# Four graph layers for 32 graphs: five graphs in flight instead of four, and the third layer's neighbour rows through device memory instead of TensorE

### What is the reference?

```python
def leaky(v): return where(v >= 0, v, 0.2 * v)

h = max(layernorm(x), 0)                      # layer 1: one head
Wh = h @ W0;  e = leaky(Wh @ a1 [:, None] + Wh @ a2 [None, :])
x = x + leaky(softmax(where(adj > 0, e, -9e15), axis=1) @ Wh)

h = max(layernorm(x), 0)                      # layer 2: 8 heads of 32
q, k, v = heads(h @ Wq), heads(h @ Wk), heads(h @ Wv)
attn = softmax(where(adj, q @ k.T / sqrt(32), -inf), axis=-1)
x = x + max(attn @ v, 0) @ Wo

h = max(layernorm(x), 0)                      # layer 3: two GAT layers
def gat_layer(h, W, a_src, a_dst, bias):      # 4 heads of 128, then 1 of 256
    xl = (h @ W).reshape(B, N, H, F)
    asrc, adst = einsum('bnhf,hf->bnh', xl, a_src), einsum('bnhf,hf->bnh', xl, a_dst)
    e = leaky(asrc[:, :, None, :] + adst[:, None, :, :])
    attn = softmax(where(mask[..., None], e, -1e9), axis=1)
    return einsum('bsdh,bshf->bdhf', attn, xl) + bias
x = x + gat_layer(elu(gat_layer(h, W1, ...)), W2, ...)

h = max(layernorm(x), 0)                      # layer 4: one head
scores = leaky((h @ w_src)[:, :, None] + (h @ w_dst)[:, None, :] + b)
x = x + softmax(where(adj + eye == 0, -inf, scores), axis=-1) @ h
```

### What does the change do?

- There are five slots instead of four, so graph g waits for graph g - 5. To make room, buffers are shared: `hn` is `val`; `val2` is the whole of the new `qkT`, which holds q and k before; `adj_in` is its half for k; the setup buffers lie in the last slot's `z` and `pT`.
- The eight transposes of a graph that spread the third layer's neighbour terms of four heads (rwa0, rwa1), and their two PSUM banks, are gone. ScalarE's queue writes the terms (128 x 2 x 4 values, 4 KB) to device memory (wr2), waits for that write, and begins a transfer that reads them back into all 128 partitions (br2, 512 KB in SBUF); VectorE reads its row there with a stride of four values.
- All tables of planned times are new, those of SyncE's loads and stores included, which before were in a fixed order; a load of adj now waits for the second use of its buffer by TensorE. The idle transposes number 231 instead of 312 and stand elsewhere.
- `ev2_1` waits for `z2_0`, since the spread terms share the buffer that it fills.

The diff, cut to its core (tables of times and renamings are left out):

```diff
-    SLOTS = range(4)
+    SLOTS = range(5)
...
-        a0_bc = sb("a0_bc", [P, 2, D])
-        att1_bc = sb("att1_bc", [P, 2, HEADS2, F2])
-        att2_bc = sb("att2_bc", [P, 2, D])
-        products = sb("products", [P, CH * 2 * D])
...
-        adj_in = per_slot("adj_in", [P, T, N], i32)
...
-        hn = per_slot("hn", [P, T, D + 4])
...
-        val2 = per_slot("val2", [P, T, FH])
...
-        qT = per_slot("qT", [P, C, N])
-        kT = per_slot("kT", [P, C, N])
+        qkT = per_slot("qkT", [P, 2, C, N])
...
+        hn = val
         oT = hT
+        val2 = [q[:].rearrange("p t c n -> p t (c n)") for q in qkT]
+        adj_in = [q[:, 1].bitcast(i32) for q in qkT]
+        qT, kT = [q[:, 0] for q in qkT], [q[:, 1] for q in qkT]
+        terms = [m[:, 2:4].rearrange("p h t n -> p (h t n)") for m in pT]
         e = [[m[:, h:h + 2].rearrange("p h t n -> p (h t n)")[:, 0:2 * N] for h in (0, 2)] for m in z]
         junk = [m[:, 2:4].rearrange("p h t n -> p (h t) n") for m in z]
         h1T = [m[:].rearrange("p (k a) t n -> p k a t n", a=2)[:, :, 0] for m in pT]
 
+
+        products = z[-1][:].rearrange("p h t n -> p (h t n)")
+        a0_bc, att2_bc = pT[-1][:, 0], pT[-1][:, 1]
+        att1_bc = pT[-1][:, 2:4].rearrange("p i t n -> p i (t n)").rearrange("p i (h f) -> p i h f", h=HEADS2)
...
         TIMES = {
...
-                ("hT1", 130.62), ("k", 138.16), ("q", 138.3), ("S0", 140.19), ("tz0", 144.94), ("S1", 148.55),
...
-                ("ouE", 129.16), ("hTE1", 136.47), ("kE", 138.18), ("qE", 138.32), ("xn1", 140.23), ("xn0", 140.31),
...
+                ("hT1", 467.03), ("k", 468.99), ("q", 469.46), ("S0", 474.35), ("tz0", 484.2), ("S1", 489.83),
...
+                ("ouE", 464.74), ("hTE1", 468.97), ("kE", 473.59), ("qE", 474.33), ("xn0", 478.81), ("xn1", 482.05),
...
         }
...
         SPARE_TURNS = {
-            ("mt", 0): 50, ("pj0", 0): 4, ("rw0", 0): 4, ("ou0", 0): 30, ("hT1", 0): 14, ("k", 0): 4, ("S0", 0): 6,
-            ("S1", 0): 4, ("tz0", 0): 16, ("tz2", 0): 13, ("hT2", 0): 8, ("tz1", 1): 18,
-            ("s2_1", 30): 12, ("hT2", 31): 7, ("tz2_1", 31): 36, ("tz2_0", 31): 14, ("tz2b", 31): 22, ("ou3", 31): 4,
-            ("rw4", 31): 20, ("tz3b", 31): 22, ("ou4", 31): 4,
+            ("hT0", 0): 50, ("ou0", 1): 9, ("hT1", 0): 9, ("tz0", 0): 9, ("tz1", 0): 3, ("rw3", 29): 46,
+            ("tz2b", 29): 4, ("ou3", 29): 3, ("pj3", 30): 50, ("tz2_0", 31): 6, ("tz3b", 30): 5, ("rw4", 31): 28,
+            ("tz3b", 31): 9,
         }
...
-            "xl0": ((TWO, "xv0"),), "xl1": ((TWO, "xv1"),), "rwa0": ((ONE, "z2_0"),), "rwa1": ((ONE, "z2_1"),),
+            "xl0": ((TWO, "xv0"),), "xl1": ((TWO, "xv1"),),
...
 
-        ONCE = ("col0", "col1", "col2")
+        TRANSFERS = ("wr2", "br2")
+        ONCE = ("col0", "col1", "col2", "lwv", "lwo", "lw1", "lw2")
         nth = {name: n for n, name in enumerate(name for who in TIMES for name, _ in TIMES[who])}
         tau = {name: time for who in TIMES for name, time in TIMES[who]}
...
+        passing = nc.dram_tensor("passing", [len(SLOTS), N * HEADS2], fp32, kind="Internal").ap()
...
             def load_adj(g):
                 s = g % len(SLOTS)
                 if g >= len(SLOTS):
-                    sp.wait_ge(pool_steps[s], at["masks", g - len(SLOTS)])
-                sp.dma_start(adj_in[s][:], adj_v[g]).then_inc(adj_loaded[s], 16)
+                    sp.wait_ge(pe_steps[s], at["s2_0", g - len(SLOTS)])
+                    sp.wait_ge(pe_steps[s], at["s2_1", g - len(SLOTS)])
+                sp.dma_start(adj_in[s], adj_v[g]).then_inc(adj_loaded[s], 16)
...
-            weight(wq_sb[:], wq, qkvo_in)
-            weight(wk_sb[:], wk, qkvo_in)
-            load_x(2)
-            load_adj(2)
-            weight(wv_sb[:], wv, qkvo_in)
-            weight(wo_sb[:], wo, qkvo_in)
-            load_x(3)
-            load_adj(3)
-            for half in range(2):
-                weight(w1_sb[:, :, half, 0:D], w1[:, half * D:(half + 1) * D], w1_in)
-            weight(w2_sb[:, :, 0:D], w2, w2_in)
-            for g in range(G):
+            weight(wq_sb[:], wq, qk_in)
+            weight(wk_sb[:], wk, qk_in)
+
+            for name, g in turns("SP"):
                 s = g % len(SLOTS)
-                if g + len(SLOTS) < G:
-                    load_adj(g + len(SLOTS))
-                    load_x(g + len(SLOTS))
-                sp.wait_ge(dve_steps[s], at["ad4", g])
-                sp.dma_start(out_v[g], x_run[s][:]).then_inc(stored[s], 16)
+                if name == "lwv":
+                    weight(wv_sb[:], wv, v_in)
+                elif name == "lwo":
+                    weight(wo_sb[:], wo, o_in)
+                elif name == "lw1":
+                    for half in range(2):
+                        weight(w1_sb[:, :, half, 0:D], w1[:, half * D:(half + 1) * D], w1_in)
+                elif name == "lw2":
+                    weight(w2_sb[:, :, 0:D], w2, w2_in)
+                elif name == "aj":
+                    load_adj(g)
+                elif name == "xi":
+                    load_x(g)
+                elif name == "store":
+                    sp.wait_ge(dve_steps[s], at["ad4", g])
+                    sp.dma_start(out_v[g], x_run[s][:]).then_inc(stored[s], 16)
...
-                elif name in ("rwa0", "rwa1"):
-                    pe.wait_ge(dve_steps[s], at["xv0", g])
-                    pe.wait_ge(dve_steps[s], at["xv1", g])
-                    for i in range(2):
-                        h = 2 * int(name[-1]) + i
-                        done = spread(b, i, lambda t: cols[s][:, t, 0, h:h + 1])
...
+                if name == "wr2":
+                    act.wait_ge(dve_steps[s], at["xv0", g])
+                    act.wait_ge(dve_steps[s], at["xv1", g])
+                    engine.dma_start(passing[s].rearrange("(t p h) -> p t h", p=P, h=HEADS2), cols[s][:, :, 0, :]).then_inc(
+                        passed_out[s], 16)
+                elif name == "br2":
+                    act.wait_ge(passed_out[s], 16 * (g // len(SLOTS) + 1))
+                    engine.dma_start(terms[s], passing[s].partition_broadcast(P)).then_inc(passed_in[s], 16)
...
                 elif name in ("ev2_0", "ev2_1"):
                     act.wait_ge(pe_steps[s], at[f"tz2_{name[-1]}", g])
+                    if name == "ev2_1":
+                        act.wait_ge(dve_steps[s], at["z2_0", g])
                     made = fn(rows(pT[s], 2 * int(name[-1]), 2), both(f"tz2_{name[-1]}", g), ACT.Copy)
...
-                made.then_inc(act_steps[s], 1)
+                if name not in TRANSFERS:
+                    made.then_inc(act_steps[s], 1)
...
                 elif name in ("z0", "z3"):
                     if name == "z0":
                         dve.wait_ge(act_steps[s], at["mtE", g])
+                        if g == SLOTS[-1]:
+                            dve.wait_ge(columns_made, 3)
...
                 elif name in ("z2_0", "z2_1"):
                     n = int(name[-1])
                     dve.wait_ge(pool_steps[s], at["dt", g])
-                    dve.wait_ge(pe_steps[s], at[f"rwa{n}", g])
-                    scores(s, lambda h: halves(bank(f"rwa{n}", g))[:, h % 2, :], mask_t[s], (2 * n, 2 * n + 1),
-                           cols[s][:, :, 1, 2 * n:2 * n + 2])
+                    dve.wait_ge(passed_in[s], 16 * (g // len(SLOTS) + 1))
+                    scores(s, lambda h: terms[s].rearrange("p (n h) -> p h n", h=HEADS2)[:, h], mask_t[s], (2 * n, 2 * n + 1), cols[s][:, :, 1, 2 * n:2 * n + 2])
...
                 elif name in ("ev2_0", "ev2_1"):
+                    if name == "ev2_1":
+                        dve.wait_ge(dve_steps[s], at["z2_0", g])
                     dve.wait_ge(pe_steps[s], at[f"tz2_{name[-1]}", g])
                     made = v.tensor_copy(rows(pT[s], 2 * int(name[-1]), 2), both(f"tz2_{name[-1]}", g))
```

More of the change, by code:

```diff
@@ L118, in four_graph_layers @@
         TIMES = {
[27 rows of a table removed]
-        }
-        START = (0.0, 40.91, 81.6, 122.38, 163.12, 203.92, 244.6, 285.3, 326.03, 366.69, 407.38, 448.19, 488.85,
-            529.56, 570.26, 610.97, 651.69, 692.39, 733.1, 773.84, 814.48, 855.25, 895.89, 936.56, 977.21, 1018.07,
-            1058.7, 1099.35, 1139.98, 1180.78, 1221.5, 1261.91)
[29 rows of a table added]
+        }
+        START = (0.0, 38.38, 77.3, 115.92, 154.1, 193.01, 231.45, 270.05, 308.72, 347.24, 385.85, 424.45, 463.05,
+            501.6, 540.19, 578.74, 617.34, 655.98, 694.51, 733.07, 771.7, 810.23, 848.84, 887.42, 925.9, 964.69,
+            1002.97, 1041.6, 1080.07, 1118.39, 1157.13, 1195.77)
         OWN = {
[96 rows of a table removed]
[125 rows of a table added]
         }
         SPARE_TURNS = {
[4 rows of a table removed]
+            ("hT0", 0): 50, ("ou0", 1): 9, ("hT1", 0): 9, ("tz0", 0): 9, ("tz1", 0): 3, ("rw3", 29): 46,
+            ("tz2b", 29): 4, ("ou3", 29): 3, ("pj3", 30): 50, ("tz2_0", 31): 6, ("tz3b", 30): 5, ("rw4", 31): 28,
+            ("tz3b", 31): 9,
         }
```

(71 more changed lines are left out.)

### Where does the old version spend its time?

How to read it: one execution, slowest core, us unless ns; L and a number is a source line. 1 busy time by engine, 2 the same in 40 slices (tenths; PEclk the granted TensorE clock), 3 DMA queues, 4 the chain that set the end, 5 groups by cost and what they waited for, 6 DMA issues and landing times.

```text
span 1357.6 us, 26997 instructions
## 1 busy us (share of the span) xinstructions
PE 1298.3 (96%) x8696; PEld 1062.6 (78%) x8696; DVE 935.8 (69%) x3896; ACT 1017.8 (75%) x2785; POOL 858.5 (63%) x1873
## 2 busy tenths in 40 slices
PE   6889999999999999999999999999999999999987
PEld 5677778788887888878878888787878878777776
DVE  3456676677777777777777777777777777777664
ACT  1578777788777778877777887777887777788752
POOL 4556666676766666666667676666767666676551
PEclk9999999999999999999999999999999999999999
DMA  6000000000000000000000000000000000000000
GB/s 198 1 1 1 25 24 1 25 25 25 25 24 1 25 25 25 24 24 25 1 24 25 25 25 25 18 7 25 25 25 25 24 8 18 25 24 9 1 0 32
DMA packets 30270, 30.97 MB, mean 23 GB/s; under 512 B 1969, under 2 KB 29745, under 8 KB 30129
## 3 DMA queue, kind: packets, MB, share of 16 engines
q1 hardware_dynamic: 28544, 27.53, 6.5%
q10 hardware_dynamic: 1584, 1.71, 0.5%
HBM read 20.84 MB, written 8.39 MB: 22 GB/s over the span
## 4 chain that ended last, share of the span: by engine, by line
PE 83%; ACT 9%; DVE 3%; issue 2%; POOL 2%; DMA 1%; SPq 0%; POOLq 0%; DVEq 0%
PE ps L501 14%; PE ps L513 11%; PE ps L604 9%; PE ps L631 8%; PE ps L563 8%; PE ps L622 8%; PE ps L520 6%; PE ps L592 5%; PE ps L576 5%; PE ps L555 4%; PE ps L507 3%; ACT z L728 2%; PE ps L541 2%; ACT z L658 2%; ACT hT L686 2%
## 5 line engine op out<-in xcount | busy, mean ns | idle before, releaser
L430 POOL TENSOR_SCALAR z<-z,rec 128x256 f32<-128x256 f32 x768 | 355.2, 483 | 129.3 <-DVE rec L878 98.0
L734 ACT ACTIVATE z<-z,neg_max 128x256 f32<-128x256 f32 x512 | 254.1, 501 | 15.5 <-DVE neg_max L867 14.0
L867 DVE CUSTOM_DVE_ANT_0 z<-ps,mask_n 128x256 f32<-128x256 f32 x512 | 186.2, 419 | 97.3 <-PE ps L576 90.4
L501 PE MATMUL ps<-ident,z 128*128 128x128 f32 x1792 | 236.1, 275 | 9.6 <-POOL z L430 8.0
L501 PEld LDWEIGHTS ps<-ident,z 128*128 128x128 f32 x1792 | 200.8, 141 | 43.3 <-POOL z L430 16.1
L802 DVE CUSTOM_DVE_ANT_0 z<-ps,mask_t 128x256 f32<-128x256 f32 x384 | 141.2, 418 | 26.6 <-PE ps L507 24.3
L658 ACT ACTIVATE z<-z,cols 128x256 f32<-128x256 f32 x320 | 137.6, 497 | 12.2 <-DVE neg_max L809 9.9
L722 ACT ACTIVATE pT<-ps 128x1024 f32<-128x1024 f32 x128 | 129.0, 1010 | 8.8 <-PE ps L501 7.4
L728 ACT ACTIVATE z<-z,neg_max 128x256 f32<-128x256 f32 x256 | 126.5, 496 | 1.1
L413 POOL TENSOR_SCALAR var_eps<-mean_var 128x2 f32<-128x2 f32 x128 | 24.8, 194 | 156.6 <-DVE mean_var L834 151.4
L604 PE MATMUL ps<-w_sb,hT 128*128 128x260 f32 x512 | 120.7, 389 | 0.6 <-ACT hT L686 0.6
(11 more groups left out here) (90 smaller groups left out, 2798.8 us busy)
## 6 DMA issues: line engine op xcount, KB each, us to landing
x_in<-in_x SPq DMA_DIRECT2D x32, 256.0 KB, 3.2
adj_in<-in_adj SPq DMA_DIRECT2D x32, 256.0 KB, 3.0
out<-x_run SPq DMA_DIRECT2D x32, 256.0 KB, 2.2
w_sb<-in_L_gnn_W SPq DMA_DIRECT2D x3, 256.0 KB, 7.9
w_sb<-in_L_gnn_W SPq DMA_DIRECT2D x1, 512.0 KB, 7.5
a_bc<-in_L_gnn_a ACTq DMA_DIRECT2D x2, 128.0 KB, 4.8
att_bc<-in_L_gnn_att_src ACTq DMA_DIRECT2D x1, 256.0 KB, 6.3
att_bc<-in_L_gnn_att_dst ACTq DMA_DIRECT2D x1, 256.0 KB, 8.4
```

The lines of the kernel that those rows point to most:

```text
L430: made = op.tensor_scalar(z[s][:, h % 4, t, :], z[s][:, h % 4, t, :], factor(h, t), 0.0, ALU.mult, ALU.add)
L501: done = tr(halves(b)[:, m, t * P:(t + 1) * P], z[s][:, h % 4, t, m * P:(m + 1) * P], ident[:])
L734: made = fn(z[s][:, h % 4, t, :], z[s][:, h % 4, t, :], ACT.Exp, scale=-1.0, bias=neg_max1[s][:, h, t:t + 1], accum_out=sum1[s][:, h, t:t ...
L867: made = v.tensor_tensor_reduce(out=z[s][:, j, t, :], in0=halves(bank(f"S{f}", g, j))[:, t, :], in1=mask_n[s][:, t, :], scale=-1.0, scalar ...
```

### How fast was the old version?

| | |
|---|---|
| time, median of 3 runs | 1360.37 us (1357.9 to 1361.15) |
| profiled execution: time, span | 1359.31 us, 1357.6 us |
| TensorE busy (matmuls) | 1298.3 us, 96% |
| ScalarE busy | 1017.8 us, 75% |
| VectorE busy | 935.8 us, 69% |
| GpSimd busy | 858.5 us, 63% |
| chain that ended last | TensorE 83%, ScalarE 9%, VectorE 3%, issue 2%, GpSimd 2%, DMA 1% |
| granted TensorE clock | full in every slice |
| TensorE in 40 slices, tenths | 6889999999999999999999999999999999999987 |

### What did the forecast say?

TensorE was taken to bound the steady part, at 39.91 us a graph. From 1360 us, 34 and 29 came off and 5 was added, giving 1302; some 4 us slower filling and draining made it 1306 us, range 1286 to 1330.

### What happened to the run time?

Slower: a run takes 1.7% more time than it did.

With the change the kernel takes 1382.62 us (median of 4 runs, 1380.51 to 1383.99), against 1359.42 us before: a ratio of 1.0169, with a 95% interval of 1.0148 to 1.019. It is slower by 23 us, 1.7%: little, but clear of the noise, where 1306 us was forecast. The span of the profiled execution is 1379.7 us.

A forecast was written before the change was run, and what follows sets the result against it.

The forecast's parts named there:

- The step that failed: ScalarE, two transfers per graph: a stall of 2 us, over 4 us to spare, late evictions costing 0.15 us a graph, 5 us.
- slower filling and draining: Start and end of the kernel: a deeper pipeline may fill and drain some 4 us more slowly.
- The transposes: TensorE's chain of waits: removing two bursts of four spreading transposes saves 1.06 us a graph, 34 us in all.
- the fifth graph: TensorE's waits for ScalarE's evictions: more work to choose from wins back 0.9 of 1.22 us a graph, some 29 us.
- The forecast's two gains: TensorE's chain: 34 us from the spreading transposes taken off, and some 29 us from the fifth graph.
- I count no change: VectorE: it keeps its instructions, reading the row from SBUF, so no change in time was counted.
- The way to the other side: ScalarE: transfers and stall take 5 us a graph, ScalarE sets the order, period 40.2 us, about 1370 us; slower: chance 0.06.

### Why was the prediction wrong?

**The main cause: ScalarE's one fixed order of work was made to carry the two transfers.** With the same transfers begun by SyncE at the same planned places the kernel took 1293.12 us instead of 1382.62: 89.5 us, where the prediction had put 5 us. That is far more than the 23 us by which the change is slower, and without it the change is 4.9% faster than the kernel before.

**The step that failed** is the one that priced ScalarE's stall. It took the busy time of ScalarE, 31.7 us of a graph's 39.9, saw over 4 us to spare, and let a stall of 2 us vanish in them but for 0.15 us. The landing was sized rightly: the write lands after 1.8 us in the median. The standstill around it was longer, 3.2 us on average, as ScalarE also waited for VectorE to copy the terms and then began the transfer back. The larger mistake is the step that let the spare time of a whole graph absorb it. ScalarE takes its steps in a fixed order, and directly behind the wait stood an eviction that TensorE needed. With ScalarE made to wait for the landing at that place and nothing else (SyncE beginning both transfers) the time rose from 1293.1 to 1334.8 us (by 39.5 us when each is compared with the kernel before as timed in the same turns), and the pace of the middle, from the write of graph 4 to that of graph 26, from 37.86 to 39.62 us a graph, with ScalarE busy 76% of the span. ScalarE's standstill there was 2.9 us each time. With the write alone begun by ScalarE it was 1.3 us, and the pace stayed at 37.85 us. So some 1.3 us could be absorbed, not 4, and what went beyond was lost nearly one for one: 36.9 us more of standing, 39.0 us more of time. In the changed kernel's page the same shows as 69.1 us that ScalarE waited for the write ahead of that eviction, and 25.0 us that TensorE waited for the eviction. The Trainium skill, page "DMA: Bandwidth & Descriptors", section "Two DMAs through the same engine are not ordered", says to make the issuing engine wait for the first transfer's semaphore before it issues one that depends on it. No run here leaves that wait out; what the runs show is that making ScalarE do it costs some 40 us.

**A second cost was not in the prediction at all.** ScalarE's queue began the write only when ScalarE had come to it in its order. With only the write begun by ScalarE, and the transfer back by SyncE, the kernel took 1334.75 us, 41.6 us above 1293.1 (39.4 us by the comparison in the same turns), and no part of it in the middle (37.85 us a graph). In six graphs at the start and the end the write began 5.8 to 14.6 us after its data were ready, behind exponentials and evictions that stood ahead of it; the write with SyncE began within 0.1 us. VectorE waited 37.1 us in seven places at the ends for the rows, against 2.1 us. The prediction added 4 us for slower filling and draining; this is ten times that. The two costs alone make 83 (or 79) of the 89.5 us; the rest was not taken apart.

**The transposes were on the chain, but dearer in the forecast.** It took 1.06 us a graph, 34 us, from the pieces of the chain. Eight idle transposes a graph, put back into the kernel of 1293.1 us, cost 21.8 us, 0.68 us a graph (19.6 us by the comparison in the same turns), for 27.0 us more of busy time. So part of a transposing burst fell into time that TensorE had idle, and a piece of the chain is not what its removal gives. What VectorE's waits for these rows and the two PSUM banks cost in the kernel before is not in this figure.

**What the fifth graph brings was not measured by itself.** The forecast had 29 us from it. The kernel of 1293.1 us gained 66.2 us on the kernel before, and with the idle transposes, near TensorE's old load, 44.4 us are left (46.6 by the comparison in the same turns). They are the fifth slot and the new tables of times together, less the dearer reads; which of the two brings how much stays open, as the one kernel with five slots and the terms spread by TensorE has an order of work that deadlocks. The forecast's two gains, 34 and 29 us, add up to nearly the 66 us measured; with the first at 20 to 22 us and the rest at 44 us or more, that is luck.

**"I count no change" on VectorE was wrong, by 8 to 12 us.** The instructions stay, but a read of every fourth value from SBUF takes 633 ns, against 418 from PSUM before. Read in a line (which takes wrong terms, so it shows the time alone), they take 441 ns, and the kernel 1370.8 instead of 1382.6 us, or 1284.9 instead of 1293.1. The Trainium skill, page "SBUF — State Buffer", section "Door 1: The DMA port swizzle", states that SBUF has 16-byte cachelines and that "each access that crosses to a new line pays a penalty"; every fourth fp32 value is one to a line, and the traces agree with 0.19 us more for 256 values. The same place puts the stride that is free at up to 4 fp32; here a stride of exactly four was not free, and the measurement decides. Not counted either were 128 reads of the normalised x, which now lie in `val` and take 482 ns instead of 417; no run separates them. The stride is a real but lesser cause: taken away, it alone does not bring the changed kernel under the one before.

**The way to the other side was named but not believed.** The prediction's rival was a stall of 5 us a graph that would make ScalarE set the order, with 1370 us and a chance of 0.06. The engine was right, and TensorE did wait for its evictions, but the rival asked for a standstill as long as the spare time of a whole graph. A standstill of some 3 us was enough, since only about 1.3 us could be absorbed at that place in the order.

**The clock** is a companion, and its share has a bound. The granted clock was full (2.4 GHz) nearly everywhere before; in the changed kernel it was 0.93 on average in the first 200 us and 0.95 after 1200 us, as stretches at its lower level (1.2 GHz), 0.979 over the span. With SyncE beginning both it was 0.99 in both stretches and 0.997 over the span; with the write alone on ScalarE 0.92 and 0.96. In the changed kernel TensorE stood idle for 5.08 us behind the late row of graph 1, the clock fell to the lower level meanwhile, and the next sixteen matmuls took 6.16 us at 0.60 on average, against 3.65 us for the same sixteen of another graph at full clock. With the write alone on ScalarE, the same 2766 matmuls of the two ends were busy 15.5 us longer than with SyncE, and TensorE stood idle 25.2 us longer. So of the 41 us that the late writes cost by these traces, some 15.5 at most are matmuls at the lower level; that is an estimate from busy times, whose ends are modelled. The clock fell with the waits; no run kept one and took the other away.

### What carries over to other kernels?

Before a transfer that must wait for another is put on a compute engine's queue, look at what stands behind it in that engine's order, not at the engine's busy share: the wait can hold up the next step nearly in full if another engine needs it, and the transfer itself is as late as the work in front of it. A queue without computing on it (here SyncE's, which also begins the loads and stores) can do both waits, even if its transfers land no sooner. It was not free of side effects: the loads of x took 5.1 us to land instead of 2.9, the stores 3.9 instead of 2.2, and the kernel gained 89.5 us all the same. Where a row is spread for an engine to read, try a layout that is read in a line; 8 to 12 us were seen here with the transfer itself unchanged, and what a transfer that lays the terms out so would cost was not measured.

### What was not expected of the hardware?

A write of 4 KB to device memory landed in 1.8 us in the median, the 256 KB store in 2.2 us, and the transfer back into 128 partitions (512 KB) in 3.8 us: this way through device memory takes about 6 us for 1024 values. In the middle of the kernel, where VectorE read the row 15 to 20 us after the write had begun, this latency itself held VectorE up for 1.1 us in all.
